# First stage of a fused kernel: another order of work within each sub, splitting moved to GpSimd, six tile buffers, expert numbers read eight at a time

## The chip, the cores and the metric

The kernel runs on one NeuronCore of one Trainium2 chip. The metric is the device time of one execution in microseconds (us); lower is better. Engines are named as in the profile: PE is TensorE (PEld its weight loads), DVE is VectorE, ACT is ScalarE, POOL is GpSimd, and SP is the engine that issues most DMAs. A name with q at the end (DVEq, SPq) is that engine's queue. The granted clock is the share of TensorE's full speed: 1.0 is 2.4 GHz, 0.5 is 1.2 GHz, and a value between them is a stretch that had both.

## The reference, cut to what matters

Input x has 4096 rows of 256 numbers. The reference adds four blocks in turn; the first two are computed by the stage that this case is about:

```python
# block 1: grouped causal attention, 16 heads of 16, groups of 64 rows, no residual inside
q, k, v = split(LN(x) @ w_qkv); q, k = rmsnorm(q), rmsnorm(k)      # rms over all 256 columns
y = softmax(mask(q k^T / 4)) v ;  attn = y @ w_proj
# block 2: mixture of experts, 8 experts of width 256, the best 2 of a row
scores = LN(x) @ gate_w + gate_b ;  top2 of 8
moe = sum over the 2: score_e * (relu(LN(x) @ w1[e] + b1[e]) @ w2[e] + b2[e])
x1 = x + attn + moe ;  xn1 = LN(x1)
```

Then follow two layers of windowed attention and a gated MLP, and a layer of linear attention with an MLP. They take the rest of the time and the change does not touch them.

## The kernel before, in words

`build` (line 160) runs the stages one after the other. `first_stage` (line 323) handles x as 32 subs of 128 rows (`NSUBS`), which are 8 front blocks of 4 subs (`NB`). All the work is unrolled in Python, and every engine has its own instruction order, written out by hand in a loop `for n in range(FIRST, LAST + 1)`. Iteration n finishes the attention of sub n and prepares those of n+1, n+2 and n+3. Engines meet only through semaphores.

What an iteration holds:

- The front of a block (`turn_front` line 601, `gate` 611, `gate_scores` 897, `choose` 904): mean and variance of each row (`front_stats` 886, DVE), one over the root (`root` 549, POOL), the normalised rows xn (`front_norm` 890, DVE), their transpose, the eight scores of a row, and the choice of two experts. One block an iteration, n = -3 to 4.
- The attention of a sub, in order: `turn_x` (633), `project_qk` (641), `squares` (818, ACT) and `rms` (545, POOL), `norm_qk` (1000, DVE), `turn_qk` (662), `scores` (671) for each half x of the heads, `maxima` (1012, DVE), `exponentials` (826, ACT, 8 instructions a half), `turn_probs` (688), `keep_turned` (835 on ACT, 1021 on DVE), `invert` (1026, DVE), `values` (696), `outputs` (1034, DVE), `project_out` (730), `add_attention` (1044, DVE). The scores of both halves lie in the PSUM tensor `wide`, single-buffered: sub n+1 can be scored only when the turned probabilities of sub n have been copied out.
- A ring of three PSUM banks (`ring`, line 441, `Ring` at 33) for all short results. The list `order` (416 to 440) says which result uses which bank in which turn: a result may be written when the one three places ahead of it in the list has been copied out. A fourth bank (`long_ring`) holds qk and the tiles' Y.

The mixture of experts is done by sorting. When all rows have chosen, `ranks` (623) in iteration RANKS = 6 and `places` (924) in the next compute where every row goes. `scatter` (557) sends four subs' rows an iteration to the DRAM tensor sorted_x, two indirect DMAs a sub, from the POOL queue. Meanwhile DVE splits the expert weights into a high and a low part (`split_piece` 980, 16 pieces, two an iteration, through a double-buffered `stage` that SP fills at line 507) and then the biases (`split_bias` 988, four in iteration 15).

At iteration MID = 16 the order of PE, ACT and DVE has an insertion: 71 tiles of 128 sorted rows, each with its own expert (`turn_tile` 738, `layer` 754, `turn_hidden` 746, `tile_high` 840, `relu` 845, `tile_low` 1049, `keep_tile` 1056). SP loads a tile into one of NX = 4 buffers `xe` (line 517) and stores the result. The expert of a tile is a number in SBUF, and `layer`, called twice a tile, reads it into a PE register each time:

```python
e = pe.value_load(owner[0:1, t:t + 1], min_val=0, max_val=NE - 1)      # line 760
```

After the tiles, iterations 16 to 32 do the attention of the other 16 subs. Beside it every iteration handles one pair of subs q = n - 17: `gather` (566, POOL, four indirect DMAs for a later pair, after `summed`), `add_experts` (1064, DVE), `root_of_sum` (553, POOL) and `norm_of_sum` (1082, DVE). On POOL `root_of_sum` stands behind the gathers. On DVE `norm_of_sum` stands at the end of the iteration, between `maxima(n + 1, 0)` and `maxima(n + 1, 1)` of the next one (lines 1151, 1163 and 1124).

## Time and profile before

| what | us |
|---|---|
| median of 3 runs (lowest, highest) | 3022.56 (3019.61, 3028.23) |
| the profiled execution, its own time | 3018.11 |
| its span in the profile | 3016.1 |
| PE busy in the span | 2556.6 (85%) |
| DVE, ACT, POOL busy | 1770.8, 1236.0, 906.3 |

The page also cuts the span into 40 equal slices of 75.4 us. The first stage fills the first eleven, up to about 825 us:

```profile
PE   6875788776479999979995999999799678999998
DVE  5665333455467777755554777776555366566652
ACT  3453223444345555543223555555222123433432
POOL 1035000233244444423443444443234111211120
PEclk8797999877689999989997999999899879999999
```

A digit is the busy share of a slice in tenths; PEclk is the granted clock in tenths. The fifth slice (301 to 377 us) to the seventh are the tiles; the four slices before them and the four after them are attention beside other work, with a lower PE share and a lower clock.

### The profile page before, as it was taken

The numbers are of one execution on the slowest core, as the hardware profiler recorded it, in microseconds if no ns is written. First come the engines' busy times: TensorE is split into PE (matmuls) and PEld (weight loads), VectorE is DVE, ScalarE is ACT, GpSimd is POOL, SyncE is SP. The second block draws the span as 40 slices with busy tenths as digits, with TensorE's granted clock in tenths as the row PEclk, the third lists the DMA queues.
The fourth block names the chain that finished last, engine by engine and source line by source line (L and its number), as shares of the span: only waits on it lengthen the run. The fifth ranks groups of instructions, "written<-read, shape, count | busy, mean of one in ns | idle before, by whom it ended". The sixth has DMA issues, their size and how long they took to land. (4 is left out here: it accounts for less than half of the span.)

```text
span 3016.1 us, 60006 instructions
## 1 busy us (share of the span) xinstructions
PE 2556.6 (85%) x22208; PEld 1981.8 (66%) x22208; DVE 1770.8 (59%) x3662; ACT 1236.0 (41%) x3605; POOL 906.3 (30%) x723
## 2 busy tenths in 40 slices
PE   6875788776479999979995999999799678999998
PEld 4653666554357777757884777777588456776777
DVE  5665333455467777755554777776555366566652
ACT  3453223444345555543223555555222123433432
POOL 1035000233244444423443444443234111211120
PEclk8797999877689999989997999999899879999999
DMA  5023222222150110011111000100121523333320
GB/s 204 2 72 121 77 77 79 62 60 68 62 164 25 33 40 24 24 36 56 48 42 39 26 25 24 49 24 15 56 63 48 111 55 81 85 78 78 71 71 15
DMA packets 304490, 180.24 MB, mean 60 GB/s; under 512 B 149824, under 2 KB 294296, under 8 KB 304296
## 3 DMA queue, kind: packets, MB, share of 16 engines
q1 hardware_dynamic: 298152, 160.77, 18.9%
q0 software_dynamic: 6144, 16.79, 1.7%
q8 instruction: 134, 2.20, 0.3%
q14 instruction: 60, 0.49, 0.1%
HBM read 108.56 MB, written 68.95 MB: 59 GB/s over the span
## 5 line engine op out<-in xcount | busy, mean ns | idle before, releaser
L1522 ACT ACTIVATE d_probs<-wide,d_nm,d_scale 128x256 f32<-128x256 f32 x512 | 283.2, 575 | 43.9 <-DVE d_nm L1616 42.5
L1318 POOL TENSOR_TENSOR d_qk<-d_rot 128x1024 f32<-128x1024 f32 x64 | 151.0, 2360 | 441.7 <-DVEq L1599 441.7
L831 ACT ACTIVATE a_probs<-wide,a_nm 128x64 f32<-128x64 f32 x512 | 152.2, 331 | 170.8 <-DVE a_nm L1019 170.8
L1324 POOL TENSOR_TENSOR d_rr<-d_ss,neghalf 128x16 f32<-128x16 f32 x64 | 186.3, 2911 | 60.7 <-DVE d_ss L1605 60.1
L1613 DVE TENSOR_REDUCE d_mx<-wide 128x2 f32<-128x512 f32 x256 | 164.2, 682 | 47.9 <-PE wide L1385 47.9
L1864 ACT ACTIVATE f_gate<-bank,b 128x512 f32<-128x512 f32 x96 | 66.1, 688 | 288.6 <-PE bank L114 288.6
L112 PE MATMUL bank<-d_wqkv_high,d_xT_high 128*128 128x512 f32 x384 | 166.2, 433 | 21.0 <-DVE d_xT_low L1576 16.1
L1799 POOL TENSOR_TENSOR f_u_low<-f_u,f_u_high 128x512 fp32r<-128x512 f32 x96 | 123.6, 1287 | 140.2 <-DVE f_u L1898 139.7
L573 POOL DMA_INDIRECT a_rows<-s_sorted_y,a_place x64 | 61.8, 965 | 328.1 <-DMA s_sorted_y<-a_t_eo 261.2
L112 PE MATMUL bank<-f_xT_high,f_w_high 128*128 128x512 f32 x384 | 153.5, 400 | 5.7 <-DVE f_xT_low L1888 5.7
L114 PE MATMUL bank<-d_wqkv_high,d_xT_low 128*128 128x512 f32 x384 | 152.6, 397 | 0.0
L113 PE MATMUL bank<-d_wqkv_low,d_xT_high 128*128 128x512 f32 x384 | 152.3, 397 | 0.0
L113 PE MATMUL bank<-f_xT_low,f_w_high 128*128 128x512 f32 x384 | 151.5, 395 | 0.0
L1420 PE MATMUL bank<-wqkv,d_v 128*64 128x128 f32 x2048 | 127.9, 278 | 27.9 <-ACT d_rdenT L1493 27.9
L114 PE MATMUL bank<-f_xT_high,f_w_low 128*128 128x512 f32 x384 | 151.4, 394 | 0.0
L1420 PEld LDWEIGHTS bank<-wqkv,d_v 128*64 128x64 f32 x2048 | 112.3, 138 | 50.5 <-issue 29.5
L1385 PE MATMUL wide<-d_kT,d_qT 64*128 64x256 f32 x1024 | 145.2, 402 | 0.0
L1528 ACT COPY wqkv<-wide 128x512 f32<-128x512 f32 x128 | 75.0, 586 | 168.5 <-PE wide L1394 168.5
L2363 DVE RECIPROCAL l_den<-l_den 128x512 f32<-128x512 f32 x32 | 107.3, 3353 | 58.1 <-ACT l_den L2286 57.4
L1591 DVE TENSOR_TENSOR d_rot<-bank,d_turn 128x512 f32<-128x512 f32 x128 | 88.0, 687 | 78.4 <-ACT d_junk L1516 72.2
L1394 PE MATMUL wide<-ident,d_probs 128*128 128x128 f32 x1024 | 133.8, 274 | 0.0
L2234 PE MATMUL bank<-l_x2T,l_fc 128*128 128x256 f32 x512 | 124.2, 394 | 3.8 <-ACT l_hT L2280 3.0
(275 smaller groups left out, 6797.3 us busy)
## 6 DMA issues: line engine op xcount, KB each, us to landing
s_heads<-l_f SPq DMA_DIRECT2D x32, 384.0 KB, 2.3
s_sorted_x<-a_n_xn SPq DMA_DIRECT2D x1, 9088.0 KB, 32.2
a_t_xe<-s_sorted_x SPq DMA_DIRECT2D x71, 128.0 KB, 2.2
s_sorted_y<-a_t_eo SPq DMA_DIRECT2D x71, 128.0 KB, 1.7
s_xm<-wqkv SPq DMA_DIRECT2D x16, 512.0 KB, 5.2
f_xin<-s_xm SPq DMA_DIRECT2D x32, 256.0 KB, 3.3
f_xres<-s_xm SPq DMA_DIRECT2D x16, 512.0 KB, 4.4
s_xl<-f_xout SPq DMA_DIRECT2D x16, 512.0 KB, 3.4
```

The source lines that it names most:

```text
L112: pe.matmul(out, a[0], b[0], start=start, stop=False)
L113: pe.matmul(out, a[0], b[1], start=False, stop=False)
L114: return pe.matmul(out, a[1], b[0], start=False, stop=stop)
L831: r = act.activation(probs[:, j, g % 2, g // 2, :], wide[:, j, g * L:(g + 1) * L], ACT.Exp, bias=nm[:, h:h + 1], scale=D16 ** -0.5, accum_ ...
L1318: pool.tensor_tensor(qk[:, :, :], rot[:, :, 0, :], rot[:, :, 1, :], ALU.add)
L1324: pool.tensor_tensor(rr[:, s % 2, :, :].rearrange("p a b -> p (a b)"), ss[:, :, :].rearrange("p a b -> p (a b)"), neghalf[:, :], ALU.pow). ...
L1385: mm = pe.matmul(wide[:, b, half * 2 * P:(half + 1) * 2 * P], qT[r, pair, :], kT[r, pair, s:s + 2, :].rearrange("p a b -> p (a b)"), start ...
L1394: mm = pe.transpose(wide[:, b, g * P:(g + 1) * P], probs[:, b, g // 2, (g % 2) * P:(g % 2 + 1) * P], ident[:, :])
L1420: mm = pe.matmul(out_ring.bank(tag)[odd * D64:(odd + 1) * D64, pair * P:(pair + 1) * P], v[:, s + k, h * D64:(h + 1) * D64], pT[:, b, 2 * ...
L1522: r = act.activation(probs[:, b, half, :], wide[:, b, half * 2 * P:(half + 1) * 2 * P], ACT.Exp, bias=nm[:, h:h + 1], scale=scale[:, h:h + ...
L1613: dve.tensor_reduce(mx[:, heads].rearrange("p (a o) -> p o a", o=2)[:, odd, :], wide[:, 2 * odd + x, :].rearrange("p (a k) -> p a k", a=2) ...
L2234: mm = pe.matmul(ring.bank(tag)[:, 0:2 * P], w["fc"][:, c, m * P:(m + 1) * P], x2T[:, pair, c, :], start=c == 0, stop=c == NCH - 1)
```

## The change

It touches `first_stage` alone, and the arithmetic stays the same but for the form of the two normalisations (x times rs plus the product -mean times rs, in place of (x - mean) times rs).

- **Front:** a table FRONT says which blocks an iteration handles: two in n = -2 and -1, and the last one in n = 2 (before 4). RANKS becomes 3 and MID 17, so 17 subs stand ahead of the tiles and 15 behind them. Scatters: at most three subs an iteration, n = 5 to 15, the first of them ahead of `rms` and the others at the end. The last pair's iteration is n = 33.
- **Order in an iteration:** `turn_qk` is done for sub n+2 (before n+1), late in the iteration and ahead of `values`. The transpose of the reciprocals is a function of its own, `turn_rden`, ahead of it. `project_out(n - 1)` moves ahead of `turn_x`, and `scores(n + 1, 0)` ahead of `turn_probs(n, 1)`. `maxima(n + 1, 1)` and `exponentials(n + 1, ...)` are in iteration n on DVE and ACT.
- **Who does what:** ACT takes over from DVE the copies of x, tk and rT, `front_norm` and `norm_of_sum`. POOL takes over `split_piece`, three an iteration from n = -1 to 4, and computes the second factor of the normalisations (`norm_factors`). `split_bias` is one an iteration, n = 8 to 11. A half's turned probabilities are copied by one instruction of one engine (x = 0 by DVE, x = 1 by ACT; before each engine copied one of two in each half). `add_experts` comes ahead of `add_attention`, and the statistics of the sum become `sum_stats`, after `norm_qk`.
- **Tiles:** NX = 6. PE reads the expert numbers eight at a time.

The diff, cut to its core:

```diff
-        NX, NY, NG = 4, 4, 4
+        NX, NY, NG = 6, 4, 4
...
-        FIRST, LAST, MID, RANKS = -4, NSUBS, NSUBS // 2, 6
+        FIRST, LAST, MID, RANKS = -4, NSUBS, NSUBS // 2 + 1, 3
+        FRONT = {-3: (0,), -2: (1, 2), -1: (3, 4), 0: (5,), 1: (6,), 2: (7,)}
...
+            if sub(n - 1) is not None:
+                order += [("proj", n - 1)]
             if sub(n + 3) is not None:
                 order += [("x", n + 3)]
...
             if sub(n + 1) is not None:
                 order += [("v", n + 1)]
...
             if sub(n) is not None:
-                order += [("rT", n), ("pv0", n), ("pv1", n)]
+                order += [("rT", n)]
...
+            if sub(n + 2) is not None:
+                order += [("tq", n + 2), ("tk", n + 2)]
+            if sub(n) is not None:
+                order += [("pv0", n), ("pv1", n)]
```

On POOL:

```diff
+                def norm_factors(rs, nmr, mv):
+
+                    pool.tensor_scalar(nmr, mv[:, :, 0], -1.0, None, ALU.mult)
+                    inverse_root(pool, rs, mv[:, :, 1], shared["eps_ln"][:, 0:mv.shape[1]], neghalf[:, 0:mv.shape[1]])
+                    pool.drain()
+                    return pool.tensor_tensor(nmr, nmr, rs, ALU.mult)
...
+                def split_piece(p):
+                    high, low, _ = pieces[p]
+                    src = stage[:, p % 2, :].rearrange("p (c n) -> p c n", c=NCH)
+                    pool.wait_ge(staged[p % 2], 16 * (p // 2 + 1))
+                    pool.tensor_copy(high, src)
+                    pool.drain()
+                    pool.tensor_tensor(low, src, high.bitcast(F32), ALU.subtract).then_inc(split, 1)
...
+                    for u in moves[0:1]:
+                        scatter(u)
                     if sub(n + 2) is not None:
                         rms(n + 2)
-                    if blk(n + 4) is not None:
-                        root(n + 4)
...
+                    for b in fronts(n + 1):
+                        if b:
+                            root(b)
                     if q is not None:
                         for u in range(2 * q + 4, min(2 * q + 6, NSUBS)):
                             gather(u)
                         root_of_sum(q)
+                    for p in range(3 * (n + 1), min(3 * (n + 2), PIECES)):
+                        if p >= 0:
+                            split_piece(p)
+                    for u in moves[1:]:
+                        scatter(u)
```

On PE:

```diff
+                def owner_numbers(first):
+
+                    _, numbers = nc.values_load_multi_w_load_instructions(
+                        owner[0:1, first:min(first + AT_ONCE, TILES)], engines=[mybir.EngineType.PE], min_val=0, max_val=NE - 1)
+                    for t, e in enumerate(numbers):
+                        expert[first + t] = e
...
-                    e = pe.value_load(owner[0:1, t:t + 1], min_val=0, max_val=NE - 1)
+                    e = expert[t]
...
+                expert, AT_ONCE = {}, 8
...
+                                if (t + 2) % AT_ONCE == 0:
+                                    owner_numbers(t + 2)
...
                     if sub(n + 2) is not None:
                         project_qk(n + 2)
+                    if sub(n - 1) is not None:
+                        project_out(n - 1)
                     if sub(n + 3) is not None:
                         turn_x(n + 3)
                     if sub(n + 1) is not None:
-                        turn_qk(n + 1)
+                        scores(n + 1, 0)
...
                     if sub(n) is not None:
                         turn_probs(n, 1)
...
                         project_v(n + 1)
...
                         scores(n + 1, 1)
+                    if sub(n) is not None:
+                        turn_rden(n)
...
+                    if sub(n + 2) is not None:
+                        turn_qk(n + 2)
                     if sub(n) is not None:
                         values(n)
```

On ACT, each line of an iteration after the change is one of these, in this order: `keep_front` of the first block, `squares(n + 2)`, copy of x(n + 3), `keep_turned(n, 1)`, `keep_front` of a second block, copy of v(n + 1), `exponentials(n + 1, 0)`, copies of rT(n), tq(n + 2) and tk(n + 2), `exponentials(n + 1, 1)`, `front_norm` of the next iteration's blocks, `norm_of_sum(q)`. On DVE: `outputs(n - 1)`, `places` (n = 4), `keep_turned(n, 0)`, `invert(n)`, `add_experts(q)`, `split_bias`, `add_attention(n - 1)`, `maxima(n + 1, 0)`, `norm_qk(n + 2)`, `gate_scores` and `choose` of the first block, `sum_stats(q)`, `front_stats` of the next iteration's blocks, `maxima(n + 1, 1)`, `gate_scores` and `choose` of a second block, `owners` (n = 4).

```diff
+                def norm_of_sum(q):
+                    act.wait_ge(rs2_ready, q + 1)
+                    if q >= 2:
+                        act.wait_ge(xn1_stored[q % 2], 16 * (q // 2))
+                    for a in range(2):
+                        r = normed(xn1[:, q % 2, a, :], acc[:, 2 * q + a, :], rs2[:, a:a + 1], nmr2[:, a:a + 1])
+                    r.then_inc(xn1_ready, 1)
```

## Rows read from the trace of the kernel before

**Rows 1.** Stretches of the first stage: us, then busy us of each engine, PEclk, DMA, GB/s

```profile
59.00:76.80 17.80, 14.31 (x203) 11.14 (x201) 10.35 (x47) 8.28 (x42) 2.10 (x4) 0.71 0.01 1
...
181.00:232.30 51.30, 39.75 (x706) 25.82 (x705) 33.00 (x81) 27.76 (x161) 32.84 (x38) 0.97 0.33 117
...
273.00:305.50 32.50, 5.44 (x157) 3.90 (x156) 13.30 (x28) 1.72 (x6) 10.86 (x13) 0.61 0.35 129
305.50:546.80 241.30, 200.21 (x1278) 161.30 (x1279) 89.76 (x212) 75.16 (x229) 0.00 (x0) 0.97 0.24 76
...
571.00:773.00 202.00, 143.77 (x2106) 98.51 (x2104) 111.75 (x312) 83.06 (x474) 67.49 (x94) 0.80 0.21 64
773.00:823.00 50.00, 22.85 (x410) 16.58 (x410) 25.92 (x74) 14.30 (x80) 11.85 (x18) 0.66 0.17 54
```

**Rows 2.** Waits from 550 to 815 us: us in total, times, longest us

```profile
ACT a_probs L831 <- DVE a_nm L1019: 110.8, 29, 7.7
DVE a_xn L1087 <- POOL a_rs L131: 73.5, 15, 5.9
```

**Rows 3.** Timeline of one iteration behind the tiles: start, us, engine, line, instruction

```profile
676.10 1.01 POOL L573 DMA_INDIRECT a_rows<-s_sorted_y,a_place  x1 [3.25 <-DVE a_acc L1071]
...
680.91 0.20 POOL L129 TENSOR_TENSOR a_rs<-a_mv,eps_ln 128x2 f32<-128x2 f32 x1
...
682.96 0.72 POOL L131 TENSOR_TENSOR a_rs<-a_rs,neghalf 128x2 f32<-128x2 f32 x1 [1.85 <-issue]
...
683.71 0.73 DVE L1087 TENSOR_SCALAR a_xn<-a_acc,a_mv,a_rs 128x256 f32<-128x256 f32 x2 [5.12 <-POOL a_rs L131]
```

**Rows 4.** POOL by line: the scatters; busy us, mean ns | idle before

```profile
L563 POOL DMA_INDIRECT s_sorted_x<-a_n_xn,a_place x64 | 62.4, 975 | 18.7 <-issue 18.7
```

**Rows 5.** Timeline of PE: turned probabilities, out-projection, scores, v, values, then qk at both clocks

```profile
272.65 0.66 PE L692 MATMUL wide<-ident,a_probs 128*128 128x128 f32 x4 [0.64 <-ACT a_probs L831]
...
273.14 1.03 PE L735 MATMUL bank<-a_wproj,a_yT 128*128 128x256 f32 x4
...
274.45 0.69 PE L684 MATMUL wide<-a_qkT 16*64 16x64 f32 x32
...
275.08 1.09 PE L656 MATMUL bank<-a_wqkv,a_xs 128*64 128x128 f32 x16
...
277.42 1.02 PE L725 MATMUL bank<-a_pT,a_v 64*32 64x64 f32 x64
...
547.70 1.95 PE L646 MATMUL bank<-a_wqkv,a_xs 128*128 128x512 f32 x4 [0.24 <-DVE a_t_eo L1061]
...
698.31 2.80 PE L646 MATMUL bank<-a_wqkv,a_xs 128*128 128x512 f32 x4
```

**Rows 6.** ACT by line, 0 to 900 us: busy us, mean ns | idle before

```profile
L831 ACT ACTIVATE a_probs<-wide,a_nm 128x64 f32<-128x64 f32 x512 | 152.2, 331 | 170.8 <-DVE a_nm L1019 170.8
...
L816 ACT COPY a_qkT<-bank 128x512 f32<-128x512 f32 x32 | 19.9, 621 | 0.4 <-PE bank L667 0.4
L816 ACT COPY a_v<-bank 128x256 f32<-128x256 f32 x32 | 11.9, 372 | 81.9 <-PE bank L656 81.9
```

**Rows 7.** Timeline ahead of the tiles: the last bias split and the first tile

```profile
296.49 0.74 DVE L997 SCALAR_TENSOR_TENSOR a_bias<-a_stage,a_part,a_bias 4x512 fp32r<-4x512 f32 x1
...
305.52 1.09 PE L743 MATMUL bank<-ident,a_t_xe 128*128 128x128 f32 x4 [27.08 <-DMA a_t_xe<-s_sorted_x]
```

**Rows 8.** Waits during the tiles (311 to 545 us), and PE's register reads (min/median/max ns)

```profile
PEld bank L763 <- issue: 54.0, 130, 0.7
PEld bank L743 <- DMA a_t_xe<-s_sorted_x: 23.8, 35, 1.8
...
L760 PEldq TENSOR_LOAD <-a_owner x142: 295/302/535, 305.7 to 544.7; - x142
```

**Rows 9.** The first staging loads on SP's timeline, and a POOL subtraction by line

```profile
19.31 24.97 SPq L507 DMA_DIRECT2D a_stage<-in_L_ffn_w  x2
...
L1799 POOL TENSOR_TENSOR f_u_low<-f_u,f_u_high 128x512 fp32r<-128x512 f32 x96 | 123.6, 1287 | 140.2 <-DVE f_u L1898 139.7
```

More of the change, by code:

```diff
@@ L449, in first_stage @@
         cleared, filled = sem("cleared"), sem("filled")
-        staged, bias_staged, split = [sem(f"staged{a}") for a in range(2)], sem("bias_staged"), sem("split")
+        staged, split = [sem(f"staged{a}") for a in range(2)], sem("split")
+        bias_staged, bias_split = sem("bias_staged"), sem("bias_split")
         stats_ready, rs_ready, xn_ready = sem("stats_ready"), sem("rs_ready"), sem("xn_ready")
@@ L580, in _ @@
                 pool.iota(number_i[:, :], [[1, TILES]], base=0, channel_multiplier=0).then_inc(consts_ready, 1)
+                root(0)
                 for n in range(FIRST, LAST + 2):
+                    q, moves = pair(n), []
+                    if RANKS + 1 < n < MID:
+                        per = -(-NSUBS // (MID - RANKS - 2))
+                        for u in range((n - RANKS - 2) * per, min(NSUBS, (n - RANKS - 1) * per)):
+                            moves.append(u)
                     if n == MID:
@@ L878, in _ @@
                              ring.bank(("v", n + 1))[:, 0:C].rearrange("p (b d) -> p b d", d=D16))
+                        exponentials(n + 1, 0)
+                    if sub(n) is not None:
+                        copy(("rT", n), rdenT[:, :, :].rearrange("p a b -> p (a b)"), ring.bank(("rT", n))[:, 0:C])
+                    if sub(n + 2) is not None:
+                        for t, kind in enumerate(("tq", "tk")):
+                            copy((kind, n + 2), qkT[:, t, :, :].rearrange("p a b -> p (a b)"), ring.bank((kind, n + 2))[:, :])
+                    if sub(n + 1) is not None:
+                        exponentials(n + 1, 1)
+                    for b in fronts(n + 1):
+                        if b:
+                            front_norm(b)
+                    if pair(n) is not None:
+                        norm_of_sum(pair(n))
             @block.vector
@@ L978, in owners @@
                     dve.tensor_copy(owner[:, :], owner_f[:, :]).then_inc(owner_ready, 1)
-                def split_piece(p):
-                    high, low, _ = pieces[p]
-                    src = stage[:, p % 2, :].rearrange("p (c n) -> p c n", c=NCH)
-                    dve.wait_ge(staged[p % 2], 16 * (p // 2 + 1))
-                    dve.tensor_copy(high, src)
-                    dve.drain()
-                    dve.tensor_tensor(low, src, high.bitcast(F32), ALU.subtract).then_inc(split, 1)
                 def split_bias(q):
@@ L1034, in outputs @@
                 def outputs(u):
-                    copy(("rT", u), rdenT[:, :, :].rearrange("p a b -> p (a b)"), ring.bank(("rT", u))[:, 0:C])
-                    dve.drain()
+                    dve.wait_ge(*ring.copied(("rT", u), 0))
                     for o in range(2):
@@ L1074, in add_experts, with sum_stats @@
                     r.then_inc(summed, 1)
-                    for s, u in enumerate(subs):
-                        dve.bn_stats(st2[:, s, :], acc[:, u, :])
+                def sum_stats(q):
+                    if q:
+                        dve.wait_ge(rs2_ready, q)
+                    for s in range(2):
+                        dve.bn_stats(st2[:, s, :], acc[:, 2 * q + s, :])
                     dve.drain()
@@ L1119, in _ @@
                                 keep_tile(t)
-                    b, q = blk(n + 4), pair(n)
-                    if b == 0:
-                        b = None
-                    if sub(n) is not None:
-                        maxima(n, 1)
-                    if blk(n + 2) is not None:
-                        gate_scores(n + 2)
+                    q = pair(n)
                     if sub(n - 1) is not None and n != MID:
@@ L1153, in _ @@
                         norm_qk(n + 2)
+                    for b in fronts(n)[0:1]:
+                        gate_scores(b)
+                        choose(b)
+                    if q is not None:
+                        sum_stats(q)
+                    for b in fronts(n + 1):
+                        if b:
+                            front_stats(b)
+                    if sub(n + 1) is not None:
+                        maxima(n + 1, 1)
+                    for b in fronts(n)[1:2]:
+                        gate_scores(b)
+                        choose(b)
                     if n == RANKS + 1:
                         owners()
-                    if RANKS < n < MID:
-                        first = (n - RANKS - 1) * 2
-                        for p in range(first, min(first + 2, PIECES)):
-                            split_piece(p)
-                        if first >= PIECES:
-                            for k in range((first - PIECES), min(first - PIECES + 4, NE // 2)):
-                                split_bias(k)
-                    if q is not None:
-                        norm_of_sum(q)
 def shifted_loads(sp, dst, src, i, loaded):
```

181 lines of the change are left out of this document (84 added, 97 removed).

## The prediction

> **What bounds the kernel now.** I read four views. The stretches of the first stage come first [rows 1]: what to see there is that no engine is full outside the tiles. Behind the tiles (571 to 773 us) PE is busy 143.8 of 202.0 us at a clock of 0.80, DVE 111.8 and ACT 83.1. The stretches are cut at DVE's reciprocals, one a sub: this one holds twelve subs, 16.8 us each, and 181 to 232.3 us holds four, 12.8 each. So a wait sets the pace of a sub, and the next view asks which. Among the waits behind the tiles [rows 2] ACT waits 110.8 us for maxima, and DVE 73.5 us for POOL's root, 4.9 us a sub. The timeline shows that these are one chain [rows 3]: POOL starts a pair's four gathers at 676.10, its root starts behind them at 680.91 and, with 1.85 us between its two halves, ends at 683.7; DVE stands before `norm_of_sum` for 5.12 us, and the maxima of the second half of the heads, for which ACT and then PE wait, stand behind it. PE's waits in turn bring the clock down, and qk takes 2.80 us where it takes 1.95 at full clock [rows 5].
>
> Ahead of the tiles (iterations 8 to 15) POOL is the bound. It issues eight scatters of 0.96 us with 0.30 between them [rows 4], 8 x 1.26 = 10.1, and a root of about 3.0 with the wait inside it that [rows 3] show (0.20 + 2.05 up to the start of its second half, 0.72). The sum, 13.1 us, is the pace measured there.
>
> At the tiles PE stands still for 27.1 us [rows 7], behind four bias splits that wait for their loads and then the tiles' first load. Then 71 tiles take 241.3 us [rows 1], 3.40 each, and in them PE's weight loads wait 54.0 us for issue at the register reads and 23.8 us for a tile's load [rows 8].
>
> **The change, term by term.** I lay one iteration after the change along its own path, from the end of PE's `values` to the next one.
>
> 1. *PE, to the end of v.* Turned probabilities 0.66, qk 1.95, out-projection 1.03, x 0.4 (estimated from two such transposes), scores 1.05 (mask and heads), turned probabilities 0.66, v 1.09 [rows 5]: 6.85, and 0.3 for hand-overs.
> 2. *ACT, behind v.* The copy of v 0.37, eight exponentials at the pitch of 152.2/512 = 0.30 us, 2.4, the copy of rT 0.4 (as that of v), of tq 0.62 [rows 6]: 3.8. `values` needs it all: pv0 uses the bank of rT, pv1 that of tq, three places ahead in the ring. This is what is late next.
> 3. *PE, `values`* 1.02 [rows 5]. The path is 6.85 + 0.3 + 3.8 + 1.02 = 12.0. PE is then busy for some 10 of 12 us; in 181 to 232.3 us it was busy 77% at 0.97 [rows 1]. I add 0.3 for a clock a little under full: **12.3 us a sub**, ahead of and behind the tiles.
>
> What lies beside it: DVE loses four copies and two normalisations a sub, over 2 us, and has 7.6 left. ACT gains the copies of x, tk, rT and the normalisation (0.8, bounded by DVE's 0.73 below and twice an ACT copy of that size, 0.74, above; they agree, and 0.1 is for the start) and holds some 9.5 us of work in 12.3. POOL and ACT form a ring behind the tiles: squares 0.9, root of qk 1.05, four gathers 4.8, `root_of_sum` with its new product 3.3 (2.8 now, plus two instructions of 0.2), `norm_of_sum` 0.8, hand-overs 0.5: 11.3 us, covered by 12.3, with 1 us to spare. If that cover goes, ACT waits inside its own order. Ahead of the tiles POOL has six scatters an iteration, 7.6 + 3.1 = 10.7, covered as well.
>
> 4. *Front, to iteration 3.* In [rows 1] the first subs pass 17.8 us apart. The gain of the shorter front is limited by POOL: in n = -1 it stands at `split_piece(0)`, and the two staging loads are issued up to 44.3 us, behind the fill of sorted_x [rows 9]; I take 50 for their landing. `rms(2)` is behind three splits. A split has a subtraction of 1.29 [rows 9] and a copy that no row shows: between nothing and 1.29, I take 0.9, since its size is the subtraction's; with the drain 2.3, and 2.6 with the reload. So for n = 0 to 2 there is a ring on POOL and DVE (its small items are estimates, summed from DVE's and POOL's short instructions): root of qk 1.1, norm 1.0, gate and choice 2.5, statistics 1.9, root 1.7, three splits 7.8: 16 us. The reciprocal of sub 0 stays at 59, that of sub 3 comes at 59 + 3 x 16 = 107.
> 5. *To the tiles.* Thirteen subs more, 160 us: 267; 9.2 to the end of that iteration, 2 for `places` (7 us of DVE, mostly in its slack): 278. The scatters end an iteration earlier and the bias splits five earlier, so the 27.1 us go but for 1. The tiles start at 278, not at 305.5: **27 us**, though one more sub is done.
> 6. *Tiles.* The load waits, 23.8/71 = 0.34 a tile, go: six buffers give two tiles' time more. Of 54.0/71 = 0.76 for issue at least half goes (142 reads become 71) and at most 0.70 (if eight numbers cost one read of 0.30 [rows 8]). 3.40 - 0.34 - (0.38 to 0.70) = 2.68 to 2.36; I take 2.55, a little nearer the costly end, because the range checks on each number remain. 71 x 0.85 less 2 at the ends: **58 us**.
> 7. *Behind the tiles.* Fifteen subs at 12.3, 185, plus 8 in the first, whose `rms` stands behind eight gathers as it does now, against 265 for sixteen now (546.8 to 811.7): **72 us**. The tail (811.7 to 826.8) has one more step of statistics and root but shorter waits: **2 us**, bounds -5 and +5.
>
> Sum: 27 + 58 + 72 + 2 = 159, some 160 us. Against the profiled execution's 3018.1 that is 2858; the median of the runs is 4.5 above that execution, so 2862 as a median. About 0.3% is what a measurement of this kernel can tell from no change.
>
> A rule speaks against moving the splits. The 96 POOL subtractions of that shape take 1.287 us on average beside a busy DVE [rows 9], so I give the splits no stretch. The Trainium skill (SBUF — State Buffer, "SBUF: two separate sides") says that VectorE and GpSimd take one port pair in turns, each for a whole instruction, when VectorE reads two SBUF inputs or runs in a two-port mode. By that rule each of 16 splits could hold VectorE up for its length: rival C.
>
> **The rivals.**
>
> *A, the forecast*, 0.55.
>
> *B, the clock stays low*, 0.17. For it: 0.80 behind the tiles now, and 0.71 at 59 to 76.8 us though PE was busy 80% [rows 1]. Against it: 0.97 at 77%. At 0.80 qk takes 2.80 for 1.95, a factor of 1.44 [rows 5]. On the items of term 1 with whole 128x128 weights, 4.7 us, that is 2.1: 14.1 us a sub. Over 28 subs 50 us more: 2912. The Trainium skill (TensorE: Matmul & The Clock Gate, "HAM oscillation — how this bites in real kernels") says that waits between bursts of matmuls bring the clock down again and again; the 0.80 agrees, and term 2 leaves such a wait.
>
> *C, POOL is late in the front*, 0.07. Each split blocks or is blocked for its 2.2 us in the ring of term 4: 16 x 2.2 = 35: 2897.
>
> *D, the register reads keep most of their price*, 0.12: 2.9 to 3.06 a tile, since the reads may still be one each. 71 x 0.35 to 0.51 = 25 to 36: about 2893.
>
> *E, the order does not do what it says*, 0.06. A wait that I missed, most likely on a ring bank, keeps the pace at 13.1 and 16.8. Then it is 13 from the bubble less the sub that is moved ahead of it, 58 from the tiles and 17 behind them for that sub: 88, 2934.
>
> *F, slower*, 0.03. The ring of POOL and ACT closes on itself: ACT waits in `norm_of_sum` for a root that stands behind gathers that stand behind the root of qk that waits for ACT. It decides from 12.3 us; to cost more than all gains it must reach 16.8 + (27 + 58)/15 = 22.5 us, twice its sum. At 24: 3018 + 15 x 7.2 - 85 = 3041, as a median 3046. Nothing in the rows doubles an item, so the chance is small.
>
> **How the numbers follow.** The predicted time is A's, 2862. Its own bounds: 11.5 to 13 us a sub (-22, +20), the tiles' 2.36 to 2.68 (-14, +9), front and tail (-10, +15): about 2816 to 2906. B, C and D give 2893 to 2912 by themselves, B with D 2937, and E 2934; the range goes from 2812 to 2945 to hold them, and leaves out F and the ends of the others' spreads. Faster by over 0.3% are A to E but for 0.01 of E, which may lose its gains: 0.96; within 0.3% 0.01; slower F's 0.03.
>
> **What the profile should show.** Term 1 to 3: reciprocals 12.3 us apart on both sides, PE's last wait before L725's matmuls being for ACT's copy of tq; clock at 0.9 or more there. Ring: ACT hardly waits for the second factor of the sum. Term 4: POOL's first split waits for its stage until about 50 us; reciprocals 16 us apart up to sub 3. Term 5: no PE wait over 3 us ahead of the first tile, at about 278. Term 6: 2.55 us a tile, no wait for a tile's load. I am wrong if a sub takes 14 us or more at full clock, or if PE waits for POOL or for a ring bank in `turn_qk`.

## The result, and the profile after

The changed kernel takes 2854.71 us (median of 4 runs, 2846.28 to 2860.34), the kernel before beside it 3021.09 (4 runs, 3017.1 to 3028.23): a ratio of 0.9444, 95% interval 0.9413 to 0.9476. The forecast was 2862 as a median, which is 7.3 us above the measured one. The profiled execution took 2857.33 us with a span of 2855.3, and 2858 was forecast for it. This last agreement, within 1 us, is luck: several terms are off by more, in both directions, and single executions lie 14 us apart. The stretches come first, cut at DVE's reciprocals as in [rows 1].

```profile
66.10:85.10 19.00, 16.25 (x196) 12.04 (x196) 7.84 (x38) 10.70 (x48) 7.14 (x12) 0.65 0.10 30
85.10:106.00 20.90, 16.96 (x200) 12.43 (x200) 8.45 (x39) 11.35 (x49) 8.06 (x13) 0.69 0.14 40
...
125.40:143.60 18.20, 10.55 (x185) 7.56 (x183) 13.32 (x32) 9.46 (x47) 9.41 (x13) 0.92 0.09 30
...
208.60:275.90 67.30, 56.60 (x1060) 41.30 (x1059) 32.93 (x82) 49.11 (x252) 37.94 (x45) 0.97 0.32 107
...
288.00:466.00 178.00, 159.54 (x1252) 157.46 (x1252) 84.04 (x206) 71.35 (x208) 0.00 (x0) 0.92 0.32 98
492.40:639.60 147.20, 123.97 (x2278) 89.60 (x2278) 94.08 (x258) 112.44 (x562) 79.82 (x126) 0.93 0.31 93
```

Behind the tiles thirteen subs pass in 147.2 us, 11.3 each, where [rows 1] have 16.8, and ACT is now the fullest engine but PE. The front is the one stretch that is worse: its first subs are 19.0 to 20.9 us apart, [rows 1] had 17.8. The waits say where each stretch is bound. They are taken from four stretches, in this order: 66 to 144 (two rows), 155 to 276, 288 to 466, 492 to 640 (two rows).

```profile
POOL a_rr L129 <- ACT a_unread L879: 22.8, 5, 5.7
...
PE bank L647 <- ACT a_n_xn L898: 10.3, 3, 4.3
...
PE bank L766 <- ACT a_qkT L873: 15.2, 11, 1.5
...
PE bank L811 <- issue: 21.1, 9, 2.9
...
ACT a_xn L898 <- POOL a_nmr L566: 29.0, 12, 3.6
...
PE bank L766 <- ACT a_qkT L873: 11.3, 11, 1.5
```

The timeline shows them at work: an iteration of the front, one ahead of the tiles, the first root behind the tiles, and the ring of POOL and ACT.

```profile
84.87 2.10 ACT L898 ACTIVATE a_n_xn<-a_acc,a_nmr,a_rs 128x256 f32<-128x256 f32 x4
...
86.59 0.61 POOL L584 CAST a_w_high<-a_stage 128x512 fp32r<-128x512 f32 x1 [0.77 <-DMA a_stage<-in_L_ffn_w]
87.34 1.26 POOL L586 TENSOR_TENSOR a_w_low<-a_stage,a_w_high 128x512 fp32r<-128x512 f32 x1
...
87.03 1.97 PE L647 MATMUL bank<-ident,a_n_xn 128*128 128x128 f32 x8 [3.41 <-ACT a_n_xn L898]
...
93.36 0.19 POOL L129 TENSOR_TENSOR a_rr<-a_ss,eps_rms 128x2 f32<-128x2 f32 x1 [4.76 <-ACT a_unread L879]
...
252.07 0.85 PE L766 MATMUL bank<-a_pT,a_v 64*32 64x64 f32 x64 [1.50 <-ACT a_qkT L873]
252.84 0.66 PE L732 MATMUL wide<-ident,a_probs 128*128 128x128 f32 x4
...
257.66 1.09 PE L696 MATMUL bank<-a_wqkv,a_xs 128*64 128x128 f32 x16
...
258.80 0.37 ACT L873 COPY a_v<-bank 128x256 f32<-128x256 f32 x1 [0.45 <-PE bank L696]
...
261.39 0.42 ACT L873 COPY a_rdenT<-bank 128x256 f32<-128x256 f32 x1
261.64 1.14 ACT L873 COPY a_qkT<-bank 128x512 f32<-128x512 f32 x2
...
262.44 1.10 PE L766 MATMUL bank<-a_pT,a_v 64*32 64x64 f32 x64 [1.50 <-ACT a_qkT L873]
...
482.43 0.96 POOL L604 DMA_INDIRECT a_rows<-s_sorted_y,a_place  x1 [0.30 <-issue]
483.41 0.20 POOL L129 TENSOR_TENSOR a_rr<-a_ss,eps_rms 128x2 f32<-128x2 f32 x1
485.61 0.71 POOL L131 TENSOR_TENSOR a_rr<-a_rr,neghalf 128x2 f32<-128x2 f32 x1 [1.99 <-issue]
487.33 1.97 PE L707 MATMUL bank<-ident,a_qk 128*128 128x128 f32 x8 [9.52 <-DVEq L1087]
...
525.54 0.88 POOL L131 TENSOR_TENSOR a_rs<-a_rs,neghalf 128x2 f32<-128x2 f32 x1 [1.72 <-issue]
526.57 0.28 POOL L566 TENSOR_TENSOR a_nmr<-a_nmr,a_rs 128x2 f32<-128x2 f32 x1
...
526.88 1.09 ACT L898 ACTIVATE a_xn<-a_acc,a_nmr,a_rs 128x256 f32<-128x256 f32 x2 [2.35 <-POOL a_nmr L566]
```

Where the time came from, in the two profiled executions: the tiles' first transposes start at 284.2 where they started at 305.5 (21.3 us); from there to the last tile's last matmul it is 185.8 us, where it was 241.3 (55.5); from there to the end of the last `values` 174.0 for fifteen subs, where it was 264.9 for sixteen (91); the tail is 1.6 longer. That is 166, less 5.3 in the rest of the kernel, which no edit touches. This last is no effect: from the last reciprocal to the end the changed kernel and its twelve variants below took 2208.5 to 2225.5 us, the kernel before 2208.9. This split is read from two traces: no variant below takes back the new order of work within a sub, which is the larger part of the 91 us.

### The profile page after: what moved, and what is told of

The parts are those of the page before. It is cut to its first block and busy times, and to the rows that moved or that the text cites. A ratio compares the mean times of both kernels' runs of the same rounds, so it can differ in the third digit from the quotient of the medians.

```text
span 2855.3 us, 59523 instructions
## 1 busy us (share of the span) xinstructions
PE 2478.7 (87%) x22144; PEld 1967.1 (69%) x22208; DVE 1691.7 (59%) x3438; ACT 1300.9 (46%) x3733; POOL 951.3 (33%) x803
## 5 line engine op out<-in xcount | busy, mean ns | idle before, releaser
L1576 ACT ACTIVATE d_probs<-wide,d_nm,d_scale 128x256 f32<-128x256 f32 x512 | 283.2, 575 | 43.9 <-DVE d_nm L1670 42.2
L1378 POOL TENSOR_TENSOR d_rr<-d_ss,neghalf 128x16 f32<-128x16 f32 x64 | 186.4, 2912 | 60.6 <-DVE d_ss L1659 60.0
L112 PE MATMUL bank<-d_wqkv_high,d_xT_high 128*128 128x512 f32 x384 | 166.5, 433 | 20.8 <-DVE d_xT_low L1630 16.0
L887 ACT ACTIVATION_READ_ACCUMULATOR a_probs<-wide,a_nm 128x1 f32 x512 | 130.7, 263 | 0.0
```

The source lines that it names most:

```text
L112: pe.matmul(out, a[0], b[0], start=start, stop=False)
L887: r = act.activation(probs[:, j, place_of, :], wide[:, j, place_of * L:(place_of + 1) * L], ACT.Exp, bias=nm[:, j, place_of:place_of + 1], ...
L1378: pool.tensor_tensor(rr[:, s % 2, :, :].rearrange("p a b -> p (a b)"), ss[:, :, :].rearrange("p a b -> p (a b)"), neghalf[:, :], ALU.pow). ...
L1576: r = act.activation(probs[:, b, half, :], wide[:, b, half * 2 * P:(half + 1) * 2 * P], ACT.Exp, bias=nm[:, h:h + 1], scale=scale[:, h:h + ...
```

## The experiments

Twelve variants of the changed kernel. Because their untouched rest varies by 17 us, each is read in the stretch that it touches; the medians follow. The kernel before was run again beside each set of variants, with medians from 3014 to 3023 us, so across sets the ratios compare better than the medians. Columns: reciprocal of sub 0 to that of sub 3; sub 7 to sub 16; the mean distance of the copies of two tiles' results; sub 17 to 18 (the first behind the tiles); sub 18 to 31; median, and ratio to the kernel before with its interval.

| variant | 0 to 3 | 7 to 16 | a tile | 17 to 18 | 18 to 31 | median | ratio |
|---|---|---|---|---|---|---|---|
| kernel after | 59.3 | 99.2 | 2.52 | 20.8 | 147.2 | 2854.7 | 0.9444 (0.9413 to 0.9476) |
| nx4 | 59.0 | 99.3 | 3.33 | 20.8 | 148.9 | 2920.2 | 0.9659 (0.9643 to 0.9675) |
| reads_two | 58.9 | 99.4 | 2.80 | 20.8 | 152.1 | 2874.8 | 0.9518 (0.9494 to 0.9541) |
| one_front | 56.6 | 112.1 | 2.52 | 20.8 | 150.2 | 2880.5 | 0.9536 (0.9510 to 0.9561) |
| front_early | 42.2 | 101.6 | 2.52 | 20.9 | 148.1 | 2846.8 | 0.9418 (0.9389 to 0.9446) |
| nx5 | 56.5 | 98.7 | 2.52 | 20.8 | 150.2 | 2859.5 | 0.9489 (0.9449 to 0.9529) |
| nx4_loads_early | 60.8 | 101.7 | 2.53 | 20.8 | 148.1 | 2861.3 | 0.9472 (0.9438 to 0.9507) |
| norm_late | 59.3 | 99.5 | 2.50 | 20.8 | 138.3 | 2851.4 | 0.9454 (0.9423 to 0.9486) |
| rT_dve | 56.6 | 96.6 | 2.49 | 20.9 | 150.8 | 2852.8 | 0.9455 (0.9428 to 0.9483) |
| splits_twice | 60.6 | 102.2 | 2.49 | 21.1 | 151.0 | 2869.4 | 0.9486 (0.9457 to 0.9514) |
| together | 44.6 | 96.2 | 2.47 | 11.1 | 134.7 | 2825.4 | 0.9354 (0.9330 to 0.9378) |
| together_8 | 42.6 | 97.0 | 2.49 | 11.2 | 134.7 | 2824.1 | 0.9339 (0.9312 to 0.9366) |
| together_1 | 43.5 | 96.5 | 2.21 | 11.2 | 133.5 | 2799.8 | 0.9286 (0.9251 to 0.9321) |

**Four buffers.**

```
-        NX, NY, NG = 6, 4, 4
+        NX, NY, NG = 4, 4, 4
```

> The changed kernel with four row buffers for the tiles in place of six. Theory (term 6: the load waits of 0.34 us a tile belong to the number of buffers): they come back, the tiles go from 2.62 to about 2.96 us each, 24 us more in all, a median near 2879. Rival 1, the loads' own latency is the bound: four buffers now last four tiles of 2.6 us in place of four of 3.4, so the wait is larger than it was, a tile returns to 3.1 us or more, and the total rises by 34 us or more. Rival 2, six buffers did nothing, the waits went with the new order of the stage: within 5 us of the changed kernel.

It cost 65 us. The theory had 24; the first rival, with a tile at 3.1 us or more and 34 us or more in all, is what came. A tile takes what it took before the change (3.33 by the same measure there), so with four buffers the new reads bring nothing in sum. The single distances show that two things cancel: between the batches they are 2.1 to 4.0 us, 2.7 in the mean, where the kernel before has mostly 2.8 to 3.8; at each of the nine batches one is 5.3 to 9.4. Waits of this variant in the tiles, and one load on its timeline:

```profile
PE bank L784 <- DMA a_t_xe<-s_sorted_x: 38.0, 47, 2.5
```

```profile
376.64 0.42 DVE L1137 COPY a_t_eo<-bank 128x256 f32<-128x256 f32 x1
...
377.14 0.32 SPq L541 DMA_DIRECT2D s_sorted_y<-a_t_eo  x1
...
377.50 0.43 SPq L532 DMA_DIRECT2D a_t_xe<-s_sorted_x  x1
...
379.86 0.33 PE L784 MATMUL bank<-ident,a_t_xe 128*128 128x128 f32 x1 [0.83 <-DMA a_t_xe<-s_sorted_x]
```

The load is issued right behind the store of a result: SP has them alternate on one queue, `load_tile(t + NX)`, then the wait for the result of tile t. Its buffer was long free: in PE's order the transposes of tile t + 3 stand ahead of the second layer of tile t, so the tile that was in it had been transposed some two tiles before. From the result to PE it is 379.86 - 376.64 = 3.2 us. That led to two runs with different predictions of what more buffers do.

**Five buffers, and four with the load one place earlier.** The second edit:

```
-                for t in range(NX):
+                for t in range(NX + 1):
                     load_tile(t)
                 for t in range(TILES):
-                    if t + NX < TILES:
-                        load_tile(t + NX)
+                    if t + NX + 1 < TILES:
+                        load_tile(t + NX + 1)
```

> The changed kernel with five row buffers for the tiles. With four a tile takes 3.33 us, with six 2.52 (first to last copy of a tile's result, over 70). Theory Q (queue position): SP issues the load of tile t+4 behind its wait for the result of tile t-1, because load and store alternate on one queue, so with four buffers a load has one tile's time to land (issue 0.4 us, 2.2 us to landing, behind a copy of 0.5 us) and the loop of result, store, load, transposes closes in 3.3 us; a fifth buffer gives two tiles' time, and the wait is gone entirely: 2.52 us a tile, the total as with six, 2855. Theory L (latency over buffers): a buffer is held 4 x 3.33 = 13.3 us from load to load, and five of them pass one tile in 13.3/5 = 2.67 us: 10 us slower than six, 2865.

> The changed kernel with four row buffers, and each load one position earlier on SP's queue: the load of tile t+5 stands ahead of the wait for the result of tile t, in place of the load of tile t+4. Theory Q: the load waits only for the transposes of tile t+1, which PE passed long before, has two tiles' time, and four buffers do what six do: 2.52 to 2.60 us a tile, a total of 2855 to 2862 where four buffers gave 2920. Theory L (four buffers cannot hold enough in flight, wherever the load stands): 3.33 us a tile stay, 2920.

Theory Q holds in both: 2.52 and 2.53 us a tile, where L had 2.67 and 3.33. The only load waits left in the second are these:

```profile
PE bank L784 <- DMA a_t_xe<-s_sorted_x: 1.2, 3, 0.6
```

So nothing was wrong with four buffers but the place of the load on SP's queue.

**Two reads a tile.** `layer` reads its number with `value_load` again, six buffers stay.

> The changed kernel with the expert's number read anew in each of a tile's two layers (142 reads of one number, six row buffers kept). Theory (term 6, and the 21 us of issue waits that nine batches still show, 0.30 us a tile): single reads cost 0.76 us a tile in weight-load waits before, so the tiles go from 2.62 to 3.08 us, 33 us more, a median near 2888. Rival: most of a single read is hidden now that no load wait stands beside it, and what remains is the range check, the same in both: less than 10 us more.

The sign was right, the size was 20 us by the tiles' pace (0.28 x 71), 20 by the medians, not 33. The distances of the copies show why: here they are an even 2.8 or 2.9 us; in the changed kernel they are 2.1 for seven tiles and 4.6 to 6.2 for the eighth, at each batch. A batch of eight costs some 3.8 us more than a plain tile, 0.48 a number. A single read costs (2.80 - 2.1)/2 = 0.35. These are prices in the tiles' pace, with all that a read entails: PE's wait, and for a batch the lower clock behind it. Waits in the tiles with two reads:

```profile
PEld bank L811 <- issue: 44.9, 134, 0.6
```

**One front block an iteration.**

```
-        FRONT = {-3: (0,), -2: (1, 2), -1: (3, 4), 0: (5,), 1: (6,), 2: (7,)}
+        FRONT = {b - 3: (b,) for b in range(NB)}
```

and RANKS 5 for 3.

> The changed kernel with one front block an iteration over eight iterations (as in the kernel before), so that the ranks come two iterations later and the scatters go four subs an iteration over eight iterations. Theory: two blocks an iteration overload the first iterations (reciprocals 18.2 to 20.9 us apart); with one they come 15 to 17 apart, and some 8 to 12 us of the first four are saved but two more iterations carry a block (some 4 us more each), while POOL's eight indirect transfers and a root, 8 x 1.26 + 3.1 = 13.2 us, pace eight iterations that took 11.0: 17 us more. Together 5 to 20 us slower than the changed kernel, 2860 to 2875. Rival: the scatters are hidden, and one block an iteration is the better front: faster than the changed kernel by 5 to 12 us, with iterations 7 to 14 at 11.0 to 11.5 us.

It is 26 us slower, beyond the upper end. The scatters do set the pace when eight are in an iteration (112.1 us for 99.2 in nine subs, most of them 13 to 15 apart). But the front part of my reason fell: with one block the subs are still 18.2 to 19.3 us apart, in five iterations and not three (a sixth, at 18.4, is the one with `places`). The price is not in how many blocks an iteration holds.

**Front blocks prepared one iteration earlier.**

```
-                    for b in fronts(n + 1):
+                    for b in fronts(n + 2):
```

on POOL (`root`), ACT (`front_norm`) and DVE (`front_stats`).

> The changed kernel with the statistics, the root and the normalisation of each front block one iteration earlier (two ahead of its transposes in place of one); nothing else moves. Theory, from the trace of the changed kernel (PE waits 3.4 to 4.3 us in each of the first three iterations for ACT's normalisation of the front block, which stands behind the exponentials): these waits go, the reciprocals of subs 0 to 4 come 14 to 17 us apart in place of 18.2 to 20.9, and the tiles start some 10 us sooner: about 2845. Rival: these iterations are full of PE's own work at a low clock and of DVE's choices, and the wait only moves to DVE or POOL: within 4 us of the changed kernel, spacing unchanged.

The spacing goes from 19.0, 20.9, 19.4 to 14.3, 14.8, 13.0, and PE's waits for ACT's `front_norm` are gone from the list. The first reciprocal is 5.3 us later (71.4), and the last one ahead of the tiles comes 9.4 us sooner. The theory holds; the median moved by 8.0 us, with intervals that overlap, so the spacing is the evidence, which three later runs repeat.

**The splits twice.** Each copy and subtraction of `split_piece` is done again in place.

> The changed kernel with each of the sixteen splits on POOL done twice over, in place, so that POOL has 1.9 us more of the same work a split, 5.7 us an iteration in iterations -1 to 4, and a drain more. Theory (read from the changed kernel's trace, where POOL waits 4.6 to 5.7 us an iteration for ACT's squares behind its splits): POOL is not the ring of the first subs as term 4 had it, the second copy fits into that wait but for its last part, and no DVE instruction is stretched: reciprocals of subs 0 to 4 at most 2 us further apart each, under 8 us in all, about 2860. Rival 1, term 4's ring on POOL: each of these iterations grows by the 5.7 us, some 25 us in all, 2880. Rival 2, a shared port (rival C): VectorE's instructions beside the splits take longer, and the total rises by more than POOL's own 31 us.

Subs 0 to 4 are 82.8 us apart where they were 77.5: 5.3 more, not 25. The one sub that passes the 2 us is the last, 22.2 for 18.2. So POOL was not the ring of the first subs. The median is 14.7 us above the changed kernel's, of which the front has these 5.3. The other 9 are in stretches that the edit does not touch; most of them, 9.8 us, stand behind the last reciprocal of the profiled execution. The expectation that no DVE instruction is stretched was wrong; this is in the last section.

**The second-half normalisation one iteration later.**

```
+                    if pair(n - 1) is not None:
+                        norm_of_sum(pair(n - 1))
                     if sub(n) is not None:
                         keep_turned(n, 1)
```

in place of the call at the end of the iteration.

> The changed kernel with ACT's second-half normalisation (xn1 of a pair) one iteration later, behind the copy of x, so that ACT no longer waits there for POOL's root. Theory: the ring of POOL and ACT (rival F's mechanism, which shows as 29.0 us of ACT waiting for the root's last product in 12 iterations behind the tiles, up to 3.6 us each, ahead of the squares that POOL's next root waits for) sets a part of the pace behind the tiles: it falls from 11.3 to about 10.6 us a sub, the pace ahead of the tiles, and the total falls by some 10 us to 2845. Rival: PE's own path sets the pace there, and ACT's wait lies in its slack: total within 4 us of 2855 and a pace of 11.2 to 11.4.

The thirteen subs behind the tiles take 138.3 us, 10.6 each, as the theory had it; nine profiled executions without this edit lie at 147.2 to 152.1 there, and ACT's wait for POOL fell from 29.0 to 3.0 us. The span of the profiled execution fell by 10.0, the median by only 3.3, and the ratio did not fall (0.9454 for 0.9444). So the gain is shown in its stretch, and not in the whole.

**The copy of rT on DVE.**

> The changed kernel with the copy of the turned reciprocals (rT, 128x256) on DVE, at the end of its iteration, in place of ACT ahead of the copy of tq. Theory (term 2: the chain v, eight exponentials, rT, tq on ACT ends last before PE's values): the chain is shorter by the 0.25 to 0.4 us of that copy, PE's wait for tq (up to 1.5 us an iteration) falls by as much, and 28 subs gain 7 to 11 us: about 2846. Rival: DVE reaches the copy only behind its maxima and its norm of q and k, so that pv0's bank comes free later than now and values waits for DVE instead: no gain or up to 10 us slower.

Ahead of the tiles it is as term 2 has it: the usual distance falls from 10.6 to 10.2 us, the length by which ACT's chain is shorter, and PE's longest wait for the copy of tq falls from 1.5 to 1.2. Behind them nothing is gained (150.8), and the whole did not move clear of noise (2852.8; 2846 was expected). Both edits together give 134.7 us there, 3.6 less than the first alone. This fits that the ring of POOL and ACT came first behind the tiles, and the chain of term 2 stood right under it.

**Together.** The four edits front_early, norm_late, rT_dve and, on POOL, `rms(n + 2)` ahead of the eight gathers at n = MID:

```
-                    if n == MID:
-                        for u in range(4):
-                            gather(u)
                     for u in moves[0:1]:
                         scatter(u)
                     if sub(n + 2) is not None:
                         rms(n + 2)
+                    if n == MID:
+                        for u in range(4):
+                            gather(u)
```

with expert numbers sixteen, eight and one at a time.

> Five edits of the changed kernel at once, each with its own stretch to read: front blocks' statistics, roots and normalisations one iteration earlier; the second-half normalisation one iteration later; the copy of rT on DVE; the first root behind the tiles ahead of the eight first gathers on POOL in place of behind them; expert numbers sixteen at a time. Theory: tiles start 9 us sooner by the first, and 4 us more by the third (10.2 us a sub in place of 10.6); tiles 2.52 to 2.45 us each, 5 us; the first sub behind them 12 to 14 us in place of 20.8, since PE waited 9.5 us there for a root behind eight gathers of 1.26 us; then 10.2 to 10.6 us a sub in place of 11.3, 9 to 15 us. Sum 33 to 40 us: 2815 to 2822. Rival, another chain ends next in each stretch (DVE, which now has rT, or the gathers that start later): under half of it, 2835 to 2845.

> The same as the run before it but with expert numbers read eight at a time, as in the changed kernel. Theory: a batch's cost is mostly per number (range checks and the read itself), so sixteen at a time save little: within 3 us of the other, tiles 2.52 us each in both. Rival: a batch has a fixed price of the 2.3 us that each of nine shows, and five batches in place of nine save up to 9 us, 0.13 us a tile.

The first root now stands ahead of the gathers, and the first sub behind the tiles takes 11.1 us in place of 20.8:

```profile
464.82 0.19 POOL L129 TENSOR_TENSOR a_rr<-a_ss,eps_rms 128x2 f32<-128x2 f32 x1 [195.41 <-ACT a_unread L879]
465.17 0.69 POOL L131 TENSOR_TENSOR a_rr<-a_rr,neghalf 128x2 f32<-128x2 f32 x1 [0.15 <-issue]
466.04 1.04 POOL L604 DMA_INDIRECT a_rows<-s_sorted_y,a_place  x1 [0.17 <-issue]
```

Behind the tiles the stretches gave what was expected or more. Ahead of them they did not: the last reciprocal there comes 9.0 us sooner, and 13 was expected. In the tiles sixteen numbers cost twice what eight do (2.47 and 2.49 us a tile, 1.4 us between the medians, the wrong way round). A larger batch saves nothing. The forecast was 2815 to 2822, and the two medians lie 2 to 3 us above its upper end.

> The four other edits of the two runs before it, with one expert number read a tile, kept for both of its layers, in place of eight or sixteen at a time. In the changed kernel the copies of the tiles' results are 2.1 us apart for seven tiles and some 5.9 us at each batch of eight, so a batch costs 3.8 us, 0.48 a number; with sixteen it is 9.1 + 2.9 us in place of twice 2.1, 7.8 us, 0.49 a number; with two single reads a tile (reads_two) they are an even 2.8 apart, 0.36 a read. Theory: the gain of the changed reads is from halving their number alone, and batching makes each dearer, since its wait can't be overlapped and the clock falls behind it: one read a tile gives 2.1 + 0.36 = 2.46 us, 2 us less in all than batches of eight, with no PE wait over 1 us. If half of a single read is hidden beside PE's queued work, 2.3 us and 13 us less, 2811. Rival: a fixed price per read instruction group makes 71 single reads dearer than 9 batches: 2.6 us a tile or more, 2832 or more.

One read a tile gives 2.21 us, below even the lower figure. The median of 2799.8 us is 24 us under that of batches of eight, but the kernel before was 9 us faster beside it as well: by the ratios it is 16 us, by the tiles' pace 20. Its distances alternate between 2.1 and 2.4. Stretch and wait of its tiles (290 to 440 us):

```profile
290.00:440.00 150.00, 148.03 (x1200) 140.29 (x1199) 81.55 (x201) 66.97 (x197) 0.00 (x0) 1.00 0.37 115
```

```profile
PEld bank L811 <- issue: 7.0, 29, 0.3
```

PE is busy 148.0 of 150 us at full clock; with batches of eight it was 159.5 of 178 at 0.92. This version is the fastest of all: 0.9286 of the kernel before.

## Why the prediction came out right, point by point

**Terms 1 to 3, the path of a sub: right path, too long.** 12.3 us were forecast, 10.6 is the usual distance ahead of the tiles and 11.3 the mean behind them (9.9 to 12.9). PE's wait for tq at `values` is there as foretold, 1.50 us, and rT_dve shows that the chain on ACT is what it waits for. The sizes: from PE's turned probabilities (252.84) to the end of v (258.75) it is 5.9 us, not 7.15. I had added durations, but in the trace each group of matmuls starts before the one ahead of it has ended (turned probabilities: 0.66 long, the next group 0.50 behind), and I added 0.3 for hand-overs on top. ACT's part is 262.44 - 258.80 = 3.6, for 3.8. The 0.3 for the clock was not needed, at 0.97. Sum 5.9 + 3.6 + 1.0 = 10.5. Ahead of the tiles the twelve subs of this kind that follow the one with `places` took 132.3 us, where 12.3 each would be 147.6: 15 us. Behind the tiles it was 174.0 us for 192.5, and 27 with the ring's price (9, next point) taken out. These 42 us are the largest error, in the change's favour.

**Cover of the ring behind the tiles: it did not hold.** I gave POOL and ACT 11.3 us, covered by 12.3. The ring's size agrees with the mean, but its cover was not 12.3: with a path of 10.5 it became the bound. ACT waits 29.0 us for the root in twelve iterations, and norm_late gives 9 us back. This is rival F's mechanism. The prediction had it decide from 12.3 us and cost more than all gains from 22.5; it decided at 11.3, because the path under it was shorter.

**Term 4, the front: the wrong ring.** Sixteen us a sub on POOL were forecast and 19.0 to 20.9 came; the reciprocal of sub 3 came at 125.4, not at 107. The first split did not wait for its stage until 50 us either: it started at 61.2, right behind a root. POOL waits there (4.8 us for ACT's squares); a split takes 0.61 + 1.26, not 0.9 + 1.29. Doubling the splits hardly moved it, moving statistics, root and normalisation an iteration ahead took 17 us out of three subs. So the chain that bounds it is DVE's statistics, POOL's root, and ACT's `front_norm` behind the exponentials, with PE waiting 2.6 to 4.3 us at `turn_front`. I had costed `front_norm` as ACT's work and never as a wait. In both kernels it stands one iteration ahead of its transposes, but before it was in the middle of DVE's iteration, and now it is at the end of ACT's. There its last instruction ends at 86.97 and the transposes start at 87.03. Why the first reciprocal is at 66 and not at 59 was not tested. The trace shows two longer waits of the same kind ahead of it:

```profile
30.39 1.97 PE L647 MATMUL bank<-ident,a_n_xn 128*128 128x128 f32 x8 [8.73 <-ACT a_n_xn L898]
...
46.78 1.95 PE L647 MATMUL bank<-ident,a_n_xn 128*128 128x128 f32 x8 [4.87 <-ACT a_n_xn L898]
```

They can't be the whole of it, since front_early has its first reciprocal later still (71.4).

**Term 5.** The bubble is gone as forecast: no wait of PE ahead of the first tile but the batch's. The tiles start at 284.2, not at 278: 18 us late from the front, 12 us of it won back by the subs behind it. `places` was put at 2 us. The sub that holds it takes 18.2 us in the changed kernel and 18.3 in front_early, whether the sub ahead of it took 19.4 or 13.0, and the sub behind it takes 11.9; so it is worth 6 (an estimate): DVE runs it ahead of the copy of the turned probabilities. Against the 12.3 + 2 of the forecast that sub is 4 us too long.

**Term 6, the tiles: right sum, wrong parts.** 2.55 forecast, 2.52 measured from copy to copy, and 55.5 of 58 us. But I had 0.34 for the load waits and 0.51 for the reads as if they were apart. With four buffers the new reads gain 0.00 (3.33 with either); with six buffers 0.28. The buffers gain 0.53 with the old reads, 0.81 with the new. The load waits were the visible end of a loop from result over store and load to the transposes, and the reads stood inside that loop. Without them the loop is shorter (2.7 us between batches in nx4), but with four buffers each batch then holds it up by 3 to 7 us. Four buffers with one read a tile were not run. And the batch is not where the reads' gain is: halving them gives 0.59 us a tile against two single reads, batching takes 0.28 of it away. Rival D had this half right: a read keeps its price.

**Term 7.** 91 us for 72, from the shorter subs. The first root behind eight gathers cost 9.7 us, where 8 were in the sum, and it did not need to stand there. The tail gave -1.6 for 2.

**Rivals B, C and E.** The clock is 0.97 and 0.93 where B had 0.80; it is low in the front (0.65 to 0.92), in the sub behind it (0.54) and in the first sub behind the tiles (0.75). C came only in part: seven DVE instructions are held up beside splits, by 3.4 us in all (last section), but the front's loss of 18 us is not the splits. E did not come.

The forecast's total is right because errors cancelled. The overestimate of the path (42 us) was met by the front (18), `places` (4), the ring behind the tiles (9), the tail (4), the tiles (3) and 5 us in the rest of the kernel, which is no effect; these are 43. The mechanism of terms 1 to 3 and 6 was right in kind; that of the front was wrong, and the cover of the ring did not hold.

## What to carry to other kernels

When waits of two kinds stand in one stretch, don't add what each would give back: ask whether they lie on one loop, and if a load waits, look at what is ahead of it on its queue before adding a buffer. Lay a path by start times, not by durations, and count a moved step also as a wait for whoever uses its result; where a cover has one us to spare, compute what happens if the covering path is shorter. Here it paid to read a register as often as it changes, one at a time beside queued work, and not in a batch that the engine had to sit through.

## What the runs showed of the hardware

A batch of register reads costs 0.48 us a number in the tiles' pace, whether of eight or sixteen, two single reads a tile cost 0.35 each, and one a tile 2.21 - 2.1 = 0.1. At each batch of eight PE stands for 2 to 3 us, and the granted clock of the tiles is 0.92; in together_1 it is 1.00, and in reads_two as well. The loads of the numbers are the smaller part (eight numbers, sixteen, one; least, median and most ns):

```profile
L797 PEldq TENSOR_LOAD <-a_owner x9: 707/825/1321, 284.9 to 447.5; - x9
...
L797 PEldq TENSOR_LOAD <-a_owner x5: 1302/1357/1373, 275.6 to 438.4; - x5
...
L797 PEldq TENSOR_LOAD <-a_owner x71: 298/484/567, 275.8 to 432.7; - x71
```

Eight at once take 0.83 us, less than three single reads of 0.30 [rows 8]. But in all variants each number also has a register instruction of 0.15 us and a check of 0.02 on PE's queue; as an estimate 0.83 + 8 x 0.17 = 2.2 us, near PE's mean wait of 2.3 a batch.

POOL and DVE do hold each other up, one instruction at a time. The copy of `wide_rden` takes 0.29 us when POOL has no split; beside a subtraction of splits_twice it took 1.32 and ended 0.15 us behind it:

```profile
86.50 1.26 POOL L587 TENSOR_TENSOR a_w_low<-a_stage,a_w_high 128x512 fp32r<-128x512 f32 x1
86.59 1.32 DVE L1111 COPY a_wide_rden<-a_rden 128x256 f32<-128x256 f32 x1
```

The copies from PSUM beside splits stayed at 0.68 or 0.69. The rule of the Trainium skill (SBUF — State Buffer, "SBUF: two separate sides"), that the two engines take a port pair in turns for a whole instruction, agrees with this copy. Its price was small here (3.4 us over seven instructions in the changed kernel, each against its length away from the splits), because few SBUF-to-SBUF instructions meet a split: in the changed kernel two of the copies took 0.51 and 0.55. The largest case there is a pair of comparisons, both inputs in SBUF, right ahead of the first reciprocal. It takes 0.32 us without a split and ends 0.07 us behind this subtraction:

```profile
63.92 1.38 DVE L1002 TENSOR_TENSOR a_chosen<-a_iota,a_topf 128x32 f32<-128x32 f32 x2
...
63.95 1.28 POOL L586 TENSOR_TENSOR a_w_low<-a_stage,a_w_high 128x512 fp32r<-128x512 f32 x1
```

The second half of POOL's root waits mostly 1.6 to 2.0 us behind gathers (1.99 behind eight, 1.72 behind four; 2.8 at most), 0.3 to 1.3 in ten of eleven cases ahead of the tiles, where scatters stand ahead of it, and 0.15 when no transfer has just been issued (465.17 above). What makes it wait was not tested.
